# A software pipeline's last six turns with an order of their own on every engine, and a second product that starts on half of its row

**Profiler page.** One profiled execution on the slowest core, in us unless ns is written; L12 is line 12 of the kernel. 1 busy time (PEld: TensorE's weight loads), 2 busy tenths in 40 slices (PEclk: granted clock), 3 DMA queues, 4 the chain that ended last, 5 costly groups with the idle time before them and its releaser, 6 DMA issues. The chain is left out here.

```text
span 2579.5 us, 45188 instructions
## 1 busy us (share of the span) xinstructions
PE 2477.8 (96%) x16389; PEld 1476.7 (57%) x16450; DVE 2189.3 (85%) x4035; ACT 1796.9 (70%) x2820; POOL 1073.0 (42%) x1236
## 2 busy tenths in 40 slices
PE   7999999999999999999999999979999999999984
PEld 4555566566566566556656656655555555555542
DVE  7999788888888889989978888656899999999986
ACT  7887587587687578667857757623777777777764
POOL 1223233233233222333323323312677777777762
PEclk9999999999999999999999999989999999999987
DMA  6553343332344254244333224223000000000000
GB/s 189 174 185 140 123 151 127 123 135 105 124 152 131 75 181 147 100 172 144 112 111 127 94 95 148 78 85 124 13 25 22 22 25 21 21 25 22 18 13 17
DMA packets 95869, 251.23 MB, mean 97 GB/s; under 512 B 10144, under 2 KB 37920, under 8 KB 86560
## 3 DMA queue, kind: packets, MB, share of 16 engines
q1 hardware_dynamic: 95648, 248.35, 27.9%
HBM read 212.14 MB, written 36.18 MB: 96 GB/s over the span
## 5 line engine op out<-in xcount | busy, mean ns | idle before, releaser
L993 DVE SCALAR_TENSOR_TENSOR m_xbc<-m_raw,m_cw,m_xbc 128x512 f32<-128x512 f32 x960 | 809.9, 844 | 142.5 <-ACT m_xbc L762 121.3
L214 PE MATMUL m_pj<-m_xs,wide 128*128 128x512 f16 x1536 | 583.3, 380 | 0.7 <-ACT m_xbc L762 0.7
L216 PE MATMUL m_pj<-m_xs,wide 128*128 128x512 f16 x1536 | 582.9, 379 | 0.0
L215 PE MATMUL m_pj<-m_xs,wide 128*128 128x512 f16 x1536 | 582.7, 379 | 0.0
L422 POOL COPY m_tails<-m_raw 128x3 f32<-128x3 f32 x320 | 92.5, 289 | 748.9 <-ACT m_xbc L762 748.6
L761 ACT ACTIVATE m_raw<-m_pj 128x512 f32<-128x512 f32 x320 | 188.9, 590 | 191.0 <-PE m_pj L216 190.5
L216 PEld LDWEIGHTS m_pj<-m_xs,wide 128*128 128x128 f16 x1536 | 150.4, 98 | 181.7 <-issue 0.8
L767 ACT ACTIVATE m_xbc<-m_xbc 128x512 f32<-128x512 f32 x320 | 200.9, 628 | 75.1 <-DVE m_xbc L993 73.8
L762 ACT ACTIVATE m_xbc<-m_pj,m_cb,m_cw 128x512 f32<-128x512 f32 x320 | 246.6, 771 | 0.0
L214 PEld LDWEIGHTS m_pj<-m_xs,wide 128*128 128x128 f16 x1536 | 153.5, 100 | 160.8 <-issue 8.1
L215 PEld LDWEIGHTS m_pj<-m_xs,wide 128*128 128x128 f16 x1536 | 150.5, 98 | 152.3 <-issue 0.8
(11 more groups left out here) (245 smaller groups left out, 5552.6 us busy)
## 6 DMA issues: line engine op xcount, KB each, us to landing
wide<-parts SPq DMA_DIRECT2D x56, 1536.0 KB, 8.2
m_cumB<-cums SPq DMA_DIRECT2D x64, 512.0 KB, 3.8
m_ecB<-ecums SPq DMA_DIRECT2D x128, 128.0 KB, 3.0
parts<-wide SPq DMA_DIRECT2D x8, 1536.0 KB, 7.9
m_xin<-in_x SPq DMA_DIRECT2D x8, 1024.0 KB, 11.5
m_xr<-in_x SPq DMA_DIRECT2D x8, 1024.0 KB, 7.3
late<-in_w1T SPq DMA_DIRECT2D x16, 512.0 KB, 5.3
x<-m_xr SPq DMA_DIRECT2D x32, 256.0 KB, 2.0
```

The lines of the kernel that those rows point to most:

```text
L214: eng.matmul(out, ahi(k), bhi(k), start=(k == 0), stop=False)
L215: eng.matmul(out, ahi(k), blo(k), start=False, stop=False)
L216: mm = eng.matmul(out, alo(k), bhi(k), start=False, stop=(k == n - 1))
L993: dve.scalar_tensor_tensor(out=acc, in0=raw[t % 2][:, k:k + T], scalar=cw[:, ch:ch + 1, k], in1=acc, op0=ALU.mult, op1=ALU.add).then_inc(S ...
```

**Starting point.**

- time, median of three: 2582.6 us
- profiled execution: 2581.26 us, its span 2579.5 us, mean granted TensorE clock 0.988
- busy share of the span: TensorE 96%, VectorE 85%, ScalarE 70%, GpSimd 42%
- 2390 to 2420 us (full turns): TensorE 29.54 of 30.00 us, VectorE 27.25, ScalarE 20.28, GpSimd 22.12; clock 1.00
- 2500 to 2520 us: TensorE 12.66 of 20.00 us, VectorE 15.93, ScalarE 8.50, GpSimd 9.94; clock 0.83
- 2520 to 2540 us: TensorE 9.38 of 20.00 us, VectorE 12.06, ScalarE 8.72, GpSimd 6.05; clock 0.74
- 2560 to 2580 us: TensorE 8.50 of 20.00 us, VectorE 7.62, ScalarE 3.85, GpSimd 1.10; clock 0.73

**Reference program.**

```python
def bitlinear(x, w, b):                      # act_quant_fake rounds a row to 8 bits by its own maximum
    dqx, dqw = act_quant_fake(x), weight_quant_fake(w)
    return jnp.einsum('btd,hd->bth', dqx, dqw) + b

x = _layernorm(x + _L0_attn_ref(x, ...))     # mixer, first phase
x = _layernorm(x + _L0_xattn_ref(x, ctx_512, Wq, Wk, Wv, Wo, bo))
h = layernorm(x, ln1_g, ln1_b)               # 512 wide
h = bitlinear(h, w1, b1)                     # 512 -> 2048
h = jax.nn.gelu(h, approximate=False)
h = layernorm(h, ln2_g, ln2_b)               # 2048 wide
h = bitlinear(h, w2, b2)                     # 2048 -> 512
x = _layernorm(x + h)
```

**Patch.** In the last six turns each engine gets an order of its own. VectorE starts a turn with the layernorm chain of the youngest chunk in that stage (`d_...`), interleaved with the hidden rows, and only then does softmax, output split, the rounding of the 2048-wide rows and the rest. GpSimd does the power of that chain first; the 2048-wide weight and bias stay on it one turn longer. ScalarE norms the hidden row before it copies the older rounded one, and in the fourth turn runs gelu ahead of the copies of the transposed row. TensorE does the output product ahead of the second product, and the second product, in all turns, waits for each half of its row by itself. Squares go to a scratch tile of their own in these turns. The full turns keep their order; the operations there are only wrapped in functions.

```diff
+        spent = kf[:, 0, 0, 0:2, :].rearrange("p k n -> p (k n)").bitcast(BF16)[:, 0:DF]
...
         def on_vector(age, cc):
...
-            return age is None and cc >= 3
+            return age is None and cc >= 4
...
# GpSimd, one turn
+                if age is None:
+                    if live(3, age, cc):
+                        power("d", m - 3, "dst_", 3)
+                    if live(5, age, cc) and not on_vector(age, cc):
+                        hid_affine()
+                    if live(1, age, cc):
+                        p_divided()
+                        power("c", m - 2, "cst", 4)
+                        power("e", m - 4, "est", 2)
+                        row_biased()
+                        power("f", m - 6, "fst_", 4)
+                        return
+                    if live(4, age, cc):
+                        power("e", m - 4, "est", 2)
+                    if live(2, age, cc):
+                        power("c", m - 2, "cst", 4)
+                    if live(6, age, cc):
+                        power("f", m - 6, "fst_", 4)
+                    if live(2, age, cc):
+                        row_biased()
+                    return
...
# TensorE, one turn
-                if live(6, age, cc):
-                    pe.wait_ge(S["h2T_put"], (m - 6) * 2 + 2)
+                def second_product():
                     for k in range(KF):
+                        if k % (KF // 2) == 0:
+                            pe.wait_ge(S["h2T_put"], (m - 6) * 2 + 1 + k // (KF // 2))
                         mm = pe.matmul(bank[5][:, :], h2T[:, k * P:(k + 1) * P], w2q[:, k, :], start=(k == 0), stop=(k == KF - 1))
                     mm.then_inc(S["f2_full"], 1)
...
+                if live(6, age, cc) and age is not None:
+                    second_product()
+                if live(2, age, cc):
+                    output_product()
+                if live(6, age, cc) and age is None:
+                    second_product()
...
# ScalarE, one turn, behind the copies of the attention
+                def hid_squares():
+                    act.wait_ge(S["est"], (m - 4) * CH["est"] + 1)
+                    act.activation(spent if age is None else squares[:, :], hid, ACT.Square, bias=nm[:, 0:1], accum_out=gsq[:, :]).then_inc(S["squared"], 1)
...
+                if age is None:
+                    late_gelu, last_gelu = not live(2, age, cc) and live(3, age, cc), live(4, age, cc) and not live(3, age, cc)
+                    if live(1, age, cc):
+                        exponentials()
+                    if live(1, age, cc) or late_gelu or not live(4, age, cc):
+                        if live(6, age, cc):
+                            put_h2(0)
+                            put_h2(1)
+                    if live(4, age, cc):
+                        gelu()
+                        hid_squares()
+                    if live(2, age, cc) and not live(1, age, cc):
+                        put_h2(0)
+                        put_h2(1)
+                    if last_gelu:
+                        put_h2(0)
+                    if live(4, age, cc):
+                        hid_norm()
+                    if last_gelu:
+                        put_h2(1)
+                    if live(5, age, cc):
+                        hid_whole()
+                    return
...
# VectorE, one turn
+                if age is None:
+
+                    if quantised:
+                        d_stats()
+                        d_mean()
+                        d_var()
+                        d_norm()
+                        d_weight()
+                    if gelued:
+                        hidden_free()
+                        hidden(0)
+                        hidden(1)
+                    if quantised:
+                        d_bias()
+                        d_max()
+                    if softmax:
+                        maxima()
+                    if gelued:
+                        hidden(2)
+                        hidden(3)
+                    if quantised:
+                        d_clip()
+                        d_inverse()
+                        d_scale()
+                        d_round()
+                    if softmax:
+                        minus_maxima()
+                    if attended:
+                        o_split()
+                    if softmax:
+                        exp_sums()
+                        exp_inverse()
+                        hid_max()
+                        hid_round()
+                        e_mean()
+                        c_sum()
+                        e_var()
+                        f_sum()
+                        f_stats()
+                        f_mean()
+                        c_norm()
+                        f_var()
+                        e_shift()
+                        f_norm()
+                        return
+                    if gelued:
+                        e_mean()
+                    if gelued and not quantised:
+                        e_var()
+                        e_shift()
+                    if whole and on_vector(age, cc):
+                        second_norm_affine()
+                    if whole:
+                        hid_max()
+                    if gelued and quantised:
+                        e_var()
+                    if whole:
+                        hid_round()
+                    if gelued and quantised:
+                        e_shift()
+                    if attended:
+                        c_sum()
+                    if output:
+                        f_sum()
+                        f_stats()
+                        f_mean()
+                        f_var()
+                    if attended:
+                        c_norm()
+                    if output:
+                        f_norm()
+                    return
```

More of the change, by code:

```diff
@@ L1555, in turn, with hid_affine @@
                 c = cc % NC
-                if live(5, age, cc) and not on_vector(age, cc):
+                def hid_affine():
                     hid = h1[:, (cc - 5) % 2, :]
@@ L1562, in turn, with p_divided @@
                     pool.tensor_tensor(hid, hid, n2[:, :], ALU.add).then_inc(S["n2_add"], 1)
[L1563 to L1568, removed]
+                def p_divided():
                     p3 = pr[:, (cc - 1) % 2, :].rearrange("p (h m) -> p h m", h=H)
@@ L1572, in turn, with row_biased @@
                     pool.tensor_tensor(p3, p3, hr[:, :].unsqueeze(2).broadcast_to([P, H, M_CTX]), ALU.mult).then_inc(S["p_done"], 1)
-                if isinstance(m, int) and m == 2:
+                def row_biased():
+                    if m == 2:
+                        pool.wait_ge(S["fold_full"], B * FOLDS)
+                    pool.wait_ge(S["x2_set"], m - 1)
+                    if m >= 6:
+                        pool.wait_ge(S["fst_"], (m - 6) * CH["fst_"] + 1)
+                    pool.tensor_tensor(x2b[:, (c - 2) % NC, :], x2[:, cc % 2, :], b2[:, :], ALU.add).then_inc(S["x2b_set"], 1)
+                if age is None:
[20 more added lines that the diff above has]
+                if live(5, age, cc):
+                    hid_affine()
+                pool.wait_ge(S[f"xa_in{cc % 2}"], came(m, n, cc))
+                if m >= 4:
+                    pool.wait_ge(S["cst"], (m - 4) * CH["cst"] + 1)
+                pool.tensor_tensor(x1b[:, c, :], xa[:, cc % 2, :], bo[:, :], ALU.add).then_inc(S["x1b_set"], 1)
+                if live(1, age, cc):
+                    p_divided()
+                if m == 2:
                     pool.wait_ge(S["rows_in"], 6 * 16)
@@ new lines, in gelu, with hid_norm @@
+                def gelu():
+                    act.wait_ge(S["h1_set"], (m - 4) * 4 + 4)
+                    act.activation(hid, hid, ACT.Gelu, accum_out=gsum[:, :]).then_inc(S["gelu"], 1)
+                def hid_squares():
+                    act.wait_ge(S["est"], (m - 4) * CH["est"] + 1)
+                    act.activation(spent if age is None else squares[:, :], hid, ACT.Square, bias=nm[:, 0:1], accum_out=gsq[:, :]).then_inc(S["squared"], 1)
+                def hid_norm():
+                    act.wait_ge(S["est"], (m - 4) * CH["est"] + 3)
+                    act.activation(hid, hid, ACT.Identity, scale=rs["e"][:, 0:1], bias=nmr[:, 0:1]).then_inc(S["h_norm"], 1)
@@ L1803, in turn @@
                 if live(6, age, cc):
[L1804 to L1807, removed]
+                    put_h2(0)
+                    put_h2(1)
                 if live(4, age, cc):
[L1810 to L1813, removed]
+                    gelu()
+                    hid_squares()
                 if live(5, age, cc):
[L1815 to L1818, removed]
+                    hid_whole()
                 if live(4, age, cc):
-                    act.wait_ge(S["est"], (m - 4) * CH["est"] + 3)
-                    act.activation(hid, hid, ACT.Identity, scale=rs["e"][:, 0:1], bias=nmr[:, 0:1]).then_inc(S["h_norm"], 1)
+                    hid_norm()
```

(132 more changed lines are left out.)

19 lines of the change are left out of this document (15 added, 4 removed).

**Estimate beforehand.** The last six turns were taken as a relay between engines, without one shared limit. Terms 1.4 + 0.3 - 1.0 gave +0.7 us, the first turn about 1.3 more: +2 us, 2584.5 us, range 2577 to 2590.

**Outcome.** Change in run time: +1.2%.

The changed kernel takes 2611.79 us (median of four runs, 2611.31 to 2613.1) against 2581.95 us before (also four runs): a ratio of 1.0116, 95% interval 1.0099 to 1.0134. It is 29.8 us slower. 2584.5 us was predicted, with 2590 us as the upper end.

What follows compares the result with a forecast made beforehand.

Steps and rivals of the forecast that it cites:

- The strongest way to be wrong: First two draining turns: softmax and hidden rows behind the youngest chain, later steps 4 to 6 us late; 2589 us, slower 0.20.
- The order's own price: Last six turns: net cost of the new order through later copies and longer queues, +2 us in total.
- the slow output product: First draining turn: output product after idling may take the second product's slow pace; with longer VectorE queue about 1.3 us.
- +0.7 us: Third draining turn onward: 1.4 us lost at the transposed copy, plus 0.3, less 1.0 from the split wait.
- the last VectorE pair of weight and bias: Fourth draining turn: the last chunk's affine pair, behind the older chunk's output, starts near 2556 us instead of 2554.
- The early rounding: Third draining turn: youngest row written some 9 us earlier, little of it arriving; ScalarE's transposed copy 1.4 us later.
- The halved wait of the second product: Last second product: splitting its wait by halves of the row returns 1.0 us.

**Why the prediction was wrong.**

2584.5 us was predicted, 2577 to 2590 us as the range, and 2611.79 us measured. Below, the youngest row is the 512-wide row of the chunk that gets the first layernorm of the network, and the pair is GpSimd's weight and bias on 2048 columns, 4.5 us each.

**Main cause: a collision of VectorE and GpSimd, 21.6 of some 29 us.** The new order puts norm and weight of the youngest row (0.55 and 0.69 us alone) at the moment at which GpSimd starts the pair, and both engines work on SBUF. The two then take 4.71 and 4.87 us in each of three turns, and a last norm 4.72 us once: 29.2 us of holds. In the changed kernel's order with that row kept in PSUM the same operations, beside the same pair, took 0.81 and 0.70 us; there the pair of the fourth draining turn also waited for the last norm. That kernel took 2590.18 us instead of 2611.79 us. The step that failed is the price of VectorE's operations: the prediction took each by its duration in the old place and had no term for what GpSimd runs beside it in the new one.

**That it is a hold by the instruction, and no general slowing,** shows in a run with GpSimd's operations cut into 512 columns: 1.48 and 1.63 us for the two, 2597.27 us in all. With the pair held back until norm and weight were done, the kernel took 2596.06 us: the hold passed on to the bias (up to 3.93 us) and the rounding (2.14 us).

**The strongest way to be wrong met the order's price and not the main loss.** The prediction put the slow side at 2589 us, through softmax, hidden rows, attention and output product behind the youngest chain. Something of that kind is what is left with the youngest row in PSUM, 2590.18 us: counted from the end of the turn before, ScalarE's first copy of the attention values started 4.8 and 8.7 us later than in the kernel before, in the first two draining turns. The other 21.6 us came by a mechanism that it did not name. Moving only the statistics, norm and weight of that row forward in the old kernel cost 32.7 us (2615.09 us), so the other parts of the change are not needed for a loss of this size. The upper end of 2590 us was drawn from order alone, and so was too low.

**The order's own price was the right kind of term, mis-sized.** +2 us was summed; with the youngest row in PSUM it is at most +7.2 us (ratio 1.003, 1.002 to 1.004; 8.0 us between the two profiled executions), of which an estimated 3.9 us may belong to that variant: operations in PSUM that are 0.26 to 0.27 us longer (2.4 us in all), 0.66 us of waiting in the fourth draining turn, and a last norm still held for 0.86 us in the third. The prediction gave the first draining turn 1.3 us and the second nothing; they grew by 2.5 and 3.7 us (27.4 and 27.2 us instead of 24.9 and 23.5). One step that was passed over lies on ScalarE: the norm of the hidden row now waits for a small VectorE operation behind the attention norm (6.05 us of idle ScalarE in this variant, 0.71 us before), and the copy for the next first product stands behind it, 32.0 us after the last full turn's end instead of 22.4 us. Another is the slow output product, below. For the later turns +0.7 us was summed, and they grew by 1.8 us: the last VectorE pair of weight and bias started 3.5 us later, counted from the end of the second draining turn (44.6 us instead of 41.1), where some 1.7 us were forecast, and 1.7 us came back behind it.

**The early rounding did not arrive.** The rounded form of the youngest row was to be written some 9 us earlier in the third draining turn. It came 19.5 us after that turn's start against 19.6 us before, since both holds lie ahead of it; with the row in PSUM, and so without them, it came after 11.4 us, 8.2 us earlier, and the expectation that little of this reaches ScalarE held: the transposed copy was then still 2.3 us later than in the old kernel, where 1.4 us of loss had been forecast.

**The halved wait of the second product gave the size that was forecast, in part by luck.** From the end of the copy of the last rounded row to the start of the last sum on VectorE it took 8.76 us before and 7.72 us after: 1.04 us less, 1.0 forecast. The early norm alone in the old kernel, which keeps the whole wait, took 8.82 us; the variants with the halved wait took 7.06 to 7.73 us. The wait itself became 0.69 us shorter (0.67 us instead of 1.36); the product behind it became 0.93 us shorter (5.08 us instead of 6.01) and the transposes ahead of it 0.60 us longer (1.89 us instead of 1.29), and what share of these two the halved wait has was not run.

**The output product ran slow for a part, as feared, and cost more than was set aside.** In the first draining turn of the changed kernel some of its matmuls took 0.63 us each instead of 0.38, at a granted clock of 0.80 of full speed on average between 2465 and 2500 us (0.90 before); TensorE had stood idle for 11.5 us earlier in that turn. From first to last the product took 7.0 us, 5.4 us in the next turn. With the youngest row in PSUM it took 8.0 us, 2.6 us more than the 5.4 us of the kernel before. 1.3 us had been set aside for this and the longer queue together.

**The trace before held the warning.** GpSimd's 128x1 power took 547 ns at least but 886 ns in the median and 1547 ns at most, and a 2048-wide VectorE scaling 1282 ns alone and 1589 ns in the full turns, where it ran beside it:

```profile
2454.06 1.58 DVE L1948 TENSOR_SCALAR a_big<-a_big,late 128x2048 f32<-128x2048 f32 x1
...
2454.52 1.53 POOL L1552 TENSOR_TENSOR late<-late,a_half 128x1 f32<-128x1 f32 x1
```

In the old order, in the draining turns, all that VectorE did with two SBUF tensors, and each scaling from SBUF to SBUF of 512 columns or more, came before or after the pair; beside it ran operations with an input in PSUM, statistics and maxima, at their usual length. The dependences between the operations do not show that the old order has this merit.

**What to carry to other kernels.**

Before a VectorE operation is moved, look at what GpSimd runs at the new place: here a product or sum of two SBUF tensors, and a scaling of 512 columns from SBUF to SBUF, was held until the GpSimd instruction under way had ended, and one with an operand in PSUM was not. If the overlap can't be avoided, keep the short chain in a free bank of PSUM (21.6 us back here) or cut GpSimd's instruction into pieces (14.5 us back). Spreads between the shortest and the median duration of one and the same operation are the place to look for such collisions, since a held operation is shown as busy and not as waiting; and when a chain is pulled forward, follow the in-order queues of all engines for what is thereby put behind it.

**What the runs showed of the hardware.**

- A VectorE operation of 0.55 us that began 0.07 us after a GpSimd one of 4.49 us ended 4.71 us after its own start, and its follower took 4.87 us. GpSimd was not slowed: 4.49 and 4.55 us beside them, 4.52 and 4.53 us before.
- Held were: scaling of 512 columns from SBUF to SBUF, to f32 and to bf16 (1.30 us instead of 0.43 in pieces), and sums or products of two SBUF tensors. Not held: the same with a result in PSUM (0.81 us) or one input there (0.70 us), and in the old trace maxima and statistics that ran beside the pair, and 128x1 scalings in SBUF (0.10 to 0.15 us). The Trainium skill, page "SBUF — State Buffer", section "Who interferes with whom", says: a VectorE instruction with at most one SBUF input and outside the modes that use both ports does not contend with GpSimd, and one with two SBUF inputs contends with a GpSimd instruction that reads SBUF. The runs agree for the products, sums, maxima and statistics and for all rows with an operand in PSUM; that the held scalings ran in such a mode no run here shows by itself.
- The hold also works the other way: with the pair held back, its second operation took 4.83 to 4.87 us instead of 4.53.
